# A decoder layer: scores in two halves around a projection unit, context as 16 matmuls of 128 rows

**Profile.** One profiled execution on the slowest core, in us unless ns is written; L12 is line 12 of the kernel. 1 busy time (PEld: TensorE's weight loads), 2 busy tenths in 40 slices (PEclk: granted clock), 3 DMA queues, 4 the chain that ended last, 5 costly groups with the idle time before them and its releaser, 6 DMA issues. The chain is left out here.

```text
span 1517.5 us, 56545 instructions
## 1 busy us (share of the span) xinstructions
PE 1371.9 (90%) x25040; PEld 1283.9 (85%) x25040; DVE 897.1 (59%) x2362; ACT 546.9 (36%) x1230; POOL 353.0 (23%) x359
## 2 busy tenths in 40 slices
PE   7999999999999889999899999985889988888985
PEld 7988898988899889898889888875788888888884
DVE  4555555555445445455455545453588888888884
ACT  4222222222222222222222222221566666666661
POOL 0010100101101001010010100010356556555654
PEclk9999999999999999999999999996799999999996
DMA  4000010000000000100001000011011111111110
GB/s 140 17 20 17 17 27 17 21 17 17 22 22 20 17 17 19 25 18 19 17 19 26 17 19 16 17 35 53 21 42 49 47 48 44 48 43 49 49 38 28
DMA packets 51628, 46.04 MB, mean 30 GB/s; under 512 B 11540, under 2 KB 49848, under 8 KB 51384
## 3 DMA queue, kind: packets, MB, share of 16 engines
q1 hardware_dynamic: 51112, 41.89, 9.9%
q10 hardware_dynamic: 272, 0.52, 0.1%
HBM read 25.60 MB, written 8.39 MB: 22 GB/s over the span
## 5 line engine op out<-in xcount | busy, mean ns | idle before, releaser
L256 PE MATMUL proj_ps<-xT_hi,w_hi 128*128 128x256 f32 x1024 | 293.2, 286 | 1.5 <-DVE xT_lo L421 1.5
L256 PE MATMUL proj_ps<-xT_lo,w_hi 128*128 128x256 f32 x1024 | 290.1, 283 | 0.0
L256 PE MATMUL proj_ps<-xT_hi,w_lo 128*128 128x256 f32 x1024 | 290.1, 283 | 0.0
L504 POOL TENSOR_TENSOR prob<-prob,rowinv 128x512 f32<-128x512 f32 x64 | 67.3, 1052 | 887.2 <-DVE rowinv L458 887.2
L256 PEld LDWEIGHTS proj_ps<-xT_hi,w_hi 128*128 128x128 f32 x1024 | 196.3, 192 | 2.3 <-issue 2.1
L472 DVE TENSOR_TENSOR vecT_lo<-sv_ps,vecT_hi 128x1024 fp32r<-128x1024 f32 x64 | 78.4, 1225 | 202.1 <-ACT vecT_hi L394 202.1
L256 PEld LDWEIGHTS proj_ps<-xT_lo,w_hi 128*128 128x128 f32 x1024 | 196.4, 192 | 0.0
L256 PEld LDWEIGHTS proj_ps<-xT_hi,w_lo 128*128 128x128 f32 x1024 | 196.3, 192 | 0.0
L308 PE MATMUL oy_ps<-wo_hi,vecT_hi 128*128 128x256 f32 x512 | 157.1, 307 | 2.1 <-DVE vecT_lo L472 2.0
L308 PE MATMUL oy_ps<-wo_lo,vecT_hi 128*128 128x256 f32 x512 | 150.1, 293 | 6.5 <-issue 6.5
L308 PE MATMUL oy_ps<-wo_hi,vecT_lo 128*128 128x256 f32 x512 | 149.4, 292 | 0.6 <-issue 0.6
(11 more groups left out here) (163 smaller groups left out, 3301.6 us busy)
## 6 DMA issues: line engine op xcount, KB each, us to landing
x_nat<-in_x_dram SPq DMA_DIRECT2D x256, 32.0 KB, 1.9
x_res<-in_x_dram SPq DMA_DIRECT2D x256, 32.0 KB, 1.8
c<-yT SPq DMA_DIRECT2D x32, 256.0 KB, 2.6
out_dram<-y SPq DMA_DIRECT2D x64, 128.0 KB, 1.8
q_nat<-in_ctx_dram SPq DMA_DIRECT2D x32, 77.0 KB
yT<-in_L_attn_Wkv_dram SPq DMA_DIRECT2D x4, 512.0 KB, 6.9
yT<-in_L_attn_Wo_dram SPq DMA_DIRECT2D x2, 512.0 KB, 9.3
qT<-in_L_xattn_W_l_dram SPq DMA_DIRECT2D x1, 1024.0 KB, 5.7
```

The lines of the kernel that those rows point to most:

```text
L256: ins = pe.matmul(bank[:, h * TOK:(h + 1) * TOK], w[:, j // 4, k, c * P:(c + 1) * P], t[:, k, :], start=(m == 0), stop=(m == 5))
L504: pool.tensor_tensor(prob[:], prob[:], rowinv[:].unsqueeze(2).broadcast_to([P, NH, L]), ALU.mult).then_inc(prob_done, 1)
```

**Starting point.**

| | before |
|---|---|
| time, median of 3 runs | 1521.52 us |
| time of the profiled execution | 1519.25 us |
| its span | 1517.5 us |
| TensorE matmuls (PE) busy | 1371.9 us (90%), 25040 instructions |
| VectorE (DVE) busy | 897.1 us (59%) |
| ScalarE (ACT) busy | 546.9 us (36%) |
| GpSimd (POOL) busy | 353.0 us (23%) |
| mean granted clock of TensorE | 0.968 |

**Reference program.**

```python
# h is x, (L = 32, B = 256, 256); 16 heads of 64
q = (h @ Wq).reshape(L, B, 16, 64)
k, v = jnp.split(h @ Wkv, 2, axis=-1)      # each reshaped to (L, B, 16, 64)
score = jnp.einsum('ibnd,jbnd->ijbn', q, k) * scale
prob = jax.nn.softmax(score, axis=1)
vec = jnp.einsum('ijbn,jbnd->ibnd', prob, v).reshape(L, B, 1024)
x = layernorm(x + vec @ Wo)
```

**Change tried.** The score matmuls of a tile are issued as two halves of eight heads, with the first projection unit between them; three units stand between the output product and the context, and two behind. The scores wait for the subtraction of the tile before and for the copies of q and k, not of v; the context waits for the copies of v. Scores and context have PSUM banks of their own. The probabilities are transposed by four instructions, one for each batch column, into the diagonal blocks of a 128 x 128 matrix per head, zero elsewhere, and the context takes one matmul of 128 rows for each head in place of four of 32. VectorE copies unit 1 right behind the transposes. The transposed x has two buffers and is made in the first tile of a step.

```diff
--- before.py
+++ after.py
@@ -104,22 +104,20 @@
         w_lo = sb("w_lo", [P, 3, KT, HD], F32R)
         wo_hi = sb("wo_hi", [P, HC, D], F32R)
         wo_lo = sb("wo_lo", [P, HC, D], F32R)
-        xT_hi = sb("xT_hi", [P, KT, TOK], F32R)
-        xT_lo = sb("xT_lo", [P, KT, TOK], F32R)
+        xT_hi = [sb(f"xT_hi{u}", [P, KT, TOK], F32R) for u in range(2)]
+        xT_lo = [sb(f"xT_lo{u}", [P, KT, TOK], F32R) for u in range(2)]
         x_nat = [sb(f"x_nat{u}", [P, SGT, D]) for u in range(2)]
         qT = [qT_even, sb("qT1", [P, HC, TOK])]
         kT = [kT_even, sb("kT1", [P, HC, TOK])]
         v = [sb(f"v{u}", [P, SGT, HD]) for u in range(2)]
         prob = sb("prob", [P, NH, L])
         prob4 = prob[:].rearrange("p (r n) j -> p r n j", r=2)
-        probT = sb("probT", [P, NH, L])
+        probT = sb("probT", [P, NH, P])
         rowmax = sb("rowmax", [P, NH])
         rowsum = sb("rowsum", [P, NH])
         rowinv = sb("rowinv", [P, NH])
         vecT_hi = sb("vecT_hi", [P, HC, P], F32R)
         vecT_lo = sb("vecT_lo", [P, HC, P], F32R)
-        vecT_hi_b = vecT_hi[:].rearrange("p c (b i) -> p b c i", b=GB)
-        vecT_lo_b = vecT_lo[:].rearrange("p c (b i) -> p b c i", b=GB)
         x_res = [sb(f"x_res{g}", [P, D]) for g in range(SGT)]
         res = sb("res", [P, D])
         y_nat = sb("y_nat", [P, D])
@@ -153,10 +151,9 @@
         xT_ps = ps("xT_ps", [P, KT, TOK])
         proj_ps = [ps(f"proj_ps{u}", [P, 512]) for u in range(2)]
 
-
-        sv_ps = ps("sv_ps", [P, GB, 512])
-        s_view = sv_ps[:, 0:2, 0:NH // 2 * L].rearrange("p r (n j) -> p r n j", j=L)
-        vec_view = sv_ps[:, :, 0:HC * L].rearrange("p b (c i) -> p b c i", i=L)
+        score_ps = ps("score_ps", [P, 2, 512])
+        s_view = score_ps[:, :, 0:NH // 2 * L].rearrange("p r (n j) -> p r n j", j=L)
+        vecT_ps = ps("vecT_ps", [P, HC, P])
         oy_ps = ps("oy_ps", [P, 2, D])
         o_ps = oy_ps[:, 0, :]
         yT_ps = oy_ps[:, 1, :].rearrange("p (k t) -> p k t", k=KT)
@@ -247,12 +244,13 @@
                     if above_zero(s * (NPROJ // 2) + j // 2):
                         pe.wait_ge(evac_dve if j % 2 else evac_act, s * (NPROJ // 2) + j // 2)
                     bank = proj_ps[j % 2]
+                    hi, lo = xT_hi[s % 2], xT_lo[s % 2]
                     if j < 8:
                         for h in range(2):
                             c = (2 * j + h) % HC
                             m = 0
                             for k in range(KT):
-                                for w, t in ((w_hi, xT_hi), (w_hi, xT_lo), (w_lo, xT_hi)):
+                                for w, t in ((w_hi, hi), (w_hi, lo), (w_lo, hi)):
                                     ins = pe.matmul(bank[:, h * TOK:(h + 1) * TOK], w[:, j // 4, k, c * P:(c + 1) * P],
                                                     t[:, k, :], start=(m == 0), stop=(m == 5))
                                     m += 1
@@ -260,37 +258,39 @@
                         g, h = (j - 8) // 2, (j - 8) % 2
                         m = 0
                         for k in range(KT):
-                            for t, w in ((xT_hi, w_hi), (xT_hi, w_lo), (xT_lo, w_hi)):
+                            for t, w in ((hi, w_hi), (hi, w_lo), (lo, w_hi)):
                                 ins = pe.matmul(bank[:], t[:, k, g * P:(g + 1) * P], w[:, 2, k, h * 512:(h + 1) * 512],
                                                 start=(m == 0), stop=(m == 5))
                                 m += 1
                     ins.then_inc(proj_done, 1)
 
-                def scores(T, u, g):
-
-                    if above_zero(T):
-                        pe.wait_ge(vlo_done, T)
-                    if g == 0:
-                        pe.wait_ge(evac_act, (T // SGT + 1) * (NPROJ // 2))
-                        pe.wait_ge(evac_dve, (T // SGT + 1) * (NPROJ // 2))
-                    for n in range(NH):
+                def scores(T, u, g, half):
+                    if half == 0:
+
+                        if above_zero(T):
+                            pe.wait_ge(sub_done, T)
+
+                        pe.wait_ge(evac_act, T // SGT * (NPROJ // 2) + 4)
+                        pe.wait_ge(evac_dve, T // SGT * (NPROJ // 2) + 4)
+                    for n in range(half * NH // 2, (half + 1) * NH // 2):
                         r = (n % 2) * DH
                         for b in range(GB):
                             t0 = g * P + b * L
                             ins = pe.matmul(s_view[b * L:(b + 1) * L, n % 2, n // 2, :], qT[u][r:r + DH, n // 2, t0:t0 + L],
                                             kT[u][r:r + DH, n // 2, t0:t0 + L], start=True, stop=True)
-                    ins.then_inc(score_done, 1)
+                    if half:
+                        ins.then_inc(score_done, 1)
 
                 def context(T, u, g):
-
+                    if above_zero(T):
+                        pe.wait_ge(vlo_done, T)
                     pe.wait_ge(probT_done, T + 1)
-                    pe.wait_ge(sub_done, T + 1)
+                    pe.wait_ge(evac_act, (T // SGT + 1) * (NPROJ // 2))
+                    pe.wait_ge(evac_dve, (T // SGT + 1) * (NPROJ // 2))
                     for n in range(NH):
                         r = (n % 2) * DH
-                        for b in range(GB):
-                            rows = slice(b * L, (b + 1) * L)
-                            ins = pe.matmul(vec_view[r:r + DH, b, n // 2, :], v[u][rows, g, n * DH:(n + 1) * DH],
-                                            probT[rows, n % 2 * (NH // 2) + n // 2, :], start=True, stop=True)
+                        ins = pe.matmul(vecT_ps[r:r + DH, n // 2, :], v[u][:, g, n * DH:(n + 1) * DH],
+                                        probT[:, n % 2 * (NH // 2) + n // 2, :], start=True, stop=True)
                     ins.then_inc(pv_done, 1)
 
                 def project_out(T):
@@ -318,23 +318,26 @@
                     ins.then_inc(ytr_done, 1)
 
                 def step(s, u, pair, ahead):
-                    nxt = s + 1
                     for g in range(SGT):
                         T = s * SGT + g
-                        scores(T, u, g)
+
+                        def units(*which):
+                            if ahead:
+                                for j in which:
+                                    proj(s + 1, 6 * g + j)
+
+                        scores(T, u, g, 0)
+                        units(0)
+                        scores(T, u, g, 1)
                         if above_zero(T):
                             project_out(T - 1)
-                        if ahead:
-                            for j in range(6 * g, 6 * g + 3):
-                                proj(nxt, j)
+                        units(1, 2, 3)
                         context(T, u, g)
                         if above_zero(T):
                             ytr(T - 1)
-                        if ahead == 2 and g == SGT - 1:
+                        if ahead == 2 and g == 0:
                             xtr(u, pair + 1)
-                        if ahead:
-                            for j in range(6 * g + 3, 6 * g + 6):
-                                proj(nxt, j)
+                        units(4, 5)
 
                 pe.wait_ge(s_ident, 1)
                 xtr(0, 0)
@@ -360,9 +363,9 @@
                 def xhi(s):
 
                     act.wait_ge(xT_done, s + 1)
-                    if above_zero(s * NPROJ):
-                        act.wait_ge(proj_done, s * NPROJ)
-                    act.activation(xT_hi[:], xT_ps[:], ACT.Copy).then_inc(xhi_done, 1)
+                    if above_zero((s - 1) * NPROJ):
+                        act.wait_ge(proj_done, (s - 1) * NPROJ)
+                    act.activation(xT_hi[s % 2][:], xT_ps[:], ACT.Copy).then_inc(xhi_done, 1)
 
                 def evac(s, u, j):
                     act.wait_ge(proj_done, s * NPROJ + (j + 1))
@@ -382,22 +385,23 @@
                 def step(s, u, pair, ahead):
                     for g in range(SGT):
                         T = s * SGT + g
+                        if ahead:
+                            evac(s + 1, 1 - u, 6 * g)
                         act.wait_ge(sub_done, T + 1)
                         act.activation(prob[:], prob[:], ACT.Exp, scale=SCORE_SCALE).then_inc(exp_done, 1)
                         if ahead:
-                            evac(s + 1, 1 - u, 6 * g)
                             evac(s + 1, 1 - u, 6 * g + 2)
 
                         act.wait_ge(pv_done, T + 1)
                         if above_zero(T):
                             act.wait_ge(o_done, T)
-                        act.activation(vecT_hi_b, vec_view, ACT.Copy).then_inc(vhi_done, 1)
+                        act.activation(vecT_hi[:], vecT_ps[:], ACT.Copy).then_inc(vhi_done, 1)
                         if above_zero(T):
                             yT_copy(T - 1)
                         if ahead:
                             evac(s + 1, 1 - u, 6 * g + 4)
```

(26 more changed lines are left out.)

**Predicted.** The prediction took TensorE to bound the attention stage. From 1521.5 us it took 40 off ahead of the scores, added 18 for the context and 143 for the new wait: about 1642 us, range 1590 to 1715 us.

**Outcome.** New time over old: 1.1258, so slower.

The changed kernel takes 1711.98 us (median of four runs, 1709.86 to 1716.22) against 1521.37 us: a ratio of 1.1258, 95% interval 1.1234 to 1.1282. It is 190.6 us slower. The profiled execution took 1711.03 us, its span is 1709.2 us.

A forecast was written before the change was run, and what follows sets the result against it.

The forecast's parts named there:

- The wait: Ahead of unit 3: TensorE waits for VectorE's copy of unit 1 behind four transposes, 2.3 us in 62 tiles, 143 us.
- Its opposite: Transposes before unit 1's copy: quarter the partitions, quarter the time; wait all but vanishes, about 1500 us; chance of faster 0.06.
- The gain: Ahead of the scores: no wait for v and a split burst of small records take 40 us off.
- The context: Context matmuls on TensorE: about 1.75 us per tile with two column groups overlapping, 0.3 us more, 18 us over 64 tiles.
- the estimate: Context matmuls: from 0.215 us per 256-column record, 0.107 us per 128 columns, 3.4 us for 32 one after another.
- the prediction's case without overlap: Context matmuls: the two column groups run one after another, adding 1.9 us per tile instead of 0.3; near 1745 us.

**Why the prediction was right, and where it was mis-sized.**

The main cause of the 190.6 us is one dependence between two engines. The change replaces one transpose of the probabilities (0.71 us) by four of 703 ns on 32 partitions, and puts a fourth projection unit, unit 3, ahead of the context. That unit needs the bank of unit 1 empty, and VectorE copies that bank only behind the four transposes. TensorE waited 139.4 us for this copy, and its granted clock fell after many of these waits, which cost some 60 us more. With the copy moved ahead of the transposes, and nothing else changed, the kernel took 1580.7 us: the ratio to the kernel before fell from 1.126 to 1.041, two thirds of the loss.

The attention in numbers, from the traces. Busy matmuls overlap, so the first four rows count from each TensorE record's start to the next one's, idle time left out; all are rounded us from the first scores to the last record of the attention.

| | before | changed | changed, copy of unit 1 moved ahead | changed, one transpose | changed, old context |
|---|---|---|---|---|---|
| scores | 81 | 88 | 88 | 88 | 89 |
| context | 91 | 163 | 126 | 123 | 106 |
| projection units | 546 | 586 | 561 | 570 | 598 |
| output product | 204 | 192 | 192 | 191 | 191 |
| idle ahead of the scores | 48 | 3 | 2 | 5 | 4 |
| idle ahead of projection units | 0 | 140 | 1 | 4 | 140 |
| idle ahead of the context | 5 | 9 | 59 | 4 | 9 |
| idle ahead of the transposes of x | 0 | 0 | 17 | 34 | 1 |
| the rest | 39 | 31 | 37 | 37 | 36 |
| attention | 1015 | 1211 | 1082 | 1056 | 1174 |

**The wait.** The prediction put it at 2.3 us in each of 62 tiles, 143 us. Measured: 139.4 us, 2.15 us in the tile followed. Its opposite, that a transpose of a quarter of the partitions takes a quarter of the time, is ruled out: 703 ns each on 32 partitions against 0.71 us on 128, with 512 elements per partition in both.

**The gain.** The scores no longer wait for the copy of v, and their burst is split. The prediction took off 40 us, all of it idle time ahead of the scores. Of those 48.7 us one wait of 2.5 us is left, about 46 us off. The split did two more things that the prediction did not count, and they nearly cancel. The output product behind the scores lost 12 us, and about 7 us of idle time ahead of it. Against that, with the clock at 1.00 (the run with the copy moved), the scores took 7 us and the projection units 14 us more than before: two half bursts take 0.69 us each where the whole one took 1.26 on average, and the unit between them 1.62 us where the others took 1.43 to 1.52. So the net, about 44 us, is near the forecast partly by luck. The Trainium skill, in "TensorEngine Tiling (Array Packing)", section Key Properties, says that a change of tiling mode drains TensorE; the longer unit would fit that, but no run here separates a drain from other costs of the split, so that mechanism stays unshown.

**The context.** This term was mis-sized: forecast 1.75 us per tile and 18 us in all, with two column groups overlapping. They do overlap: 32 records that by the estimate would take 3.4 us one after another took 1.97 us, in place of 1.49 us before, so the prediction's case without overlap, near 1745 us, is out. The Trainium skill, in "TensorEngine Tiling (Array Packing)", section Key Properties, says that different tiles of the array can execute in parallel; the trace agrees for two tiles of 128 rows by 64 columns. Where TensorE kept its clock the context's busy time went from 95.7 to 127.4 us (the changed kernel with a single transpose, granted clock 0.99), 32 us rather than 18. The estimate had weak footing in two places. The record of 0.215 us that it took for full height has 77 rows (the full-height one behind it, 154 columns every 0.13 us, gives 3.5 us instead of 3.4). And the scores, from which it took the overlap, use 64 rows by 32 columns and alternate between row halves as well as column groups.

**The clock, which the prediction left out.** This is the step that made the forecast 70 us short. After the wait of 2.2 us in the tile followed the granted clock went to 0.5, and the context, right behind, took 3.15 us instead of 1.97; it took more than 1.97 us in 35 of 64 tiles. Between 100 and 1000 us the mean clock was 0.95 in the changed kernel and 0.98 before. With the copy moved ahead of the transposes it was 1.00, with a single transpose 0.99, and with the old context but the same wait still 0.95: the wait brings it, not the context. With the copy moved the context took 36 us less and the projection units 26 us less, with no change to either. So removing the wait saved more than TensorE's idle time shows: 50 us of waits for the transposes and 17 us for loads of x came up in its place (56.9 + 1.9 against 8.7 us, and 22.8 against 6.2 us), and the kernel still gained about 130 us.

**The sum.** 140 for the wait, 32 for the longer context, about 40 for the context and 26 for the projections at half clock, less 44 for the gain and its side effects, and 3 for idle time ahead of the context make 197 of the attention's 196 us; the profiled parts outside it were 5 us shorter. The forecast of 1642 us was 70 us short, and the measured 1712 us lay just inside its upper bound of 1715: the wait, its place and nearly its size were foreseen, but nothing in the range stood for the clock, so that the range held is luck.

**Order, not work.** The kernel before, given the same four transposes, lost only 20 us (1537.1 us). With the change's order and a single transpose, a kernel that leaves three of four blocks out of place, 1559.4 us remain, 42 us above the kernel before. So even without the wait the change would not pay: the 44 us saved ahead of the scores and the 12 us in the output product are outweighed by 32 us more context, 34 us more waiting for loads of x, whose transposes were moved one tile earlier, and 31 us more in scores and projections. Why the projection units took 9 us more there than with the copy moved was not isolated.

**What to carry to other kernels.**

When a unit of work is moved across a consumer's instruction in the order of one engine, walk the other engine's order too: for each buffer the moved unit reuses, ask what now stands ahead of the instruction that frees it, and add up those durations against the moment at which the first engine is ready. Do the same for the queue of loads: the transposes of x were moved one tile earlier and their loads were not. Splitting a transpose by partitions did not divide its time here, where the elements per partition stayed the same (703 ns against 0.71 us). And price a regular wait on TensorE above its length: where the granted clock falls after it, the matmuls behind it pay as well.

**What was not expected of the hardware.**

With waits of 2.2 us, one per tile of some 19 us, TensorE had stretches at 1.2 GHz: mean granted clock 0.95, and the context behind one of them 3.15 us instead of 1.97. With waits of 0.84 us in every tile the clock stayed at 1.00. The difference was 36 us in the context and 26 us in the projections.

Two f32 matmul streams of 128 rows by 64 columns, alternating between the two column halves, ran at 1.97 us for 32 records of 128 columns; one after another they would take 3.4 us by an estimate from a 77-row record of 256 columns every 0.215 us. By that the overlap is 1.7-fold.

A STREAM_TRANSPOSE of 32 partitions by 512 f32 elements took 703 ns, one of 128 partitions by 512 took 0.71 us.
